# A graph network on one core: edge-feature products moved from the first pass over the edges into the second, with the addition made in PSUM

**Trace summary.** One profiled execution on the slowest core, in us unless ns is written; L12 is line 12 of the kernel. 1 busy time (PEld: TensorE's weight loads), 2 busy tenths in 40 slices (PEclk: granted clock), 3 DMA queues, 4 the chain that ended last, 5 costly groups with the idle time before them and its releaser, 6 DMA issues.

```text
span 8354.6 us, 181116 instructions
## 1 busy us (share of the span) xinstructions
PE 5559.1 (67%) x18689; PEld 4055.8 (49%) x18690; DVE 5179.0 (62%) x20419; ACT 1753.5 (21%) x7099; POOL 6000.8 (72%) x6306
## 2 busy tenths in 40 slices
PE   6678787787465565556736666666665777777775
PEld 4445455554344444444524555544444555555554
DVE  5555555655666666666665555555555777777777
ACT  1000000000222222222420111111113333333334
POOL 5777777777577777777437777777776777777774
PEclk7655555555555555555656666566665555555555
DMA  4433333333333333333222333333322222222222
GB/s 107 106 94 97 92 99 95 94 94 96 96 82 81 81 81 81 82 81 82 50 77 80 82 81 82 82 82 82 82 80 60 69 69 69 70 68 70 70 69 64
DMA packets 977759, 680.65 MB, mean 81 GB/s; under 512 B 749197, under 2 KB 849757, under 8 KB 977692
## 3 DMA queue, kind: packets, MB, share of 16 engines
q0 software_dynamic: 226320, 388.68, 19.2%
q10 hardware_dynamic: 579188, 256.12, 11.6%
q1 hardware_dynamic: 172184, 35.17, 2.1%
HBM read 564.19 MB, written 115.11 MB: 81 GB/s over the span
## 4 chain that ended last, share of the span: by engine, by line
POOL 53%; issue 26%; PE 6%; DMA 6%; DVE 4%; DVEq 2%; ACT 1%; POOLq 1%; SPq 1%; ACTq 0%
POOL gathered_rows L629 40%; POOL R L629 13%; PE PS L753 3%; DMA R<-table,staged_index 3%; DMA gathered_rows<-table,staged_index 2%; DVEq L1345 1%; DVEq L1353 1%; PE PS L741 1%; SPq L534 0%; DVE R L1440 0%; PE PS L727 0%; POOLq L627 0%; DVE work L1365 0%; PE PS L723 0%; ACT R L1197 0%
## 5 line engine op out<-in xcount | busy, mean ns | idle before, releaser
L629 POOL DMA_INDIRECT gathered_rows<-table,staged_index x4689 | 4460.2, 951 | 1694.9 <-issue 1387.2
L753 PE MATMUL PS<-gathered_rows,work 128*128 x6656 | 2106.7, 465 | 1132.9 <-DVE work L1365 536.0
L753 PEld LDWEIGHTS PS<-gathered_rows,work 128*128 128x128 f32 x6656 | 1590.2, 298 | 1910.1 <-issue 1874.4
L629 POOL DMA_INDIRECT R<-table,staged_index x1563 | 1484.2, 950 | 524.3 <-issue 451.7
L753 PE MATMUL PS<-work 128*128 128x96 f32 x3328 | 1171.4, 475 | 799.9 <-ACT work L1053 792.2
L817 PE MATMUL PS<-gathered_rows,work 128*128 128x98 f32 x3328 | 1170.8, 472 | 472.8 <-ACT gathered_rows L1182 387.4
L753 PEld LDWEIGHTS PS<-work 128*128 128x128 f32 x3328 | 834.0, 311 | 1137.5 <-ACT work L1053 1087.8
L1388 DVE TENSOR_TENSOR R<-R,PS 128x96 f32 (+1 forms) x3328 | 1012.4, 304 | 455.6 <-PE PS L753 348.6
L1365 DVE TENSOR_SCALAR work<-iota,dst_in_block 128x128 f32<-128x128 f32 x3328 | 993.5, 299 | 402.3 <-issue 392.4
L817 PEld LDWEIGHTS PS<-gathered_rows,work 128*128 128x128 f32 x3328 | 856.5, 318 | 644.8 <-ACT gathered_rows L1182 413.6
L1380 DVE TENSOR_TENSOR work<-gathered_rows,R 128x96 f32<-128x96 f32 x1664 | 434.4, 261 | 673.0 <-ACTq L980 649.1
(11 more groups left out here) (356 smaller groups left out, 3831.1 us busy)
## 6 DMA issues: line engine op xcount, KB each, us to landing
edge_products<-R ACTq DMA_DIRECT2D x416, 192.0 KB
R<-edge_products ACTq DMA_DIRECT2D x1664, 48.0 KB
gathered_rows<-table,staged_index POOLq DMA_INDIRECT x4689
R<-dst_rows_of_step ACTq DMA_DIRECT2D x208, 256.0 KB
R<-in_eaT ACTq DMA_DIRECT2D x416, 64.0 KB
R<-table,staged_index POOLq DMA_INDIRECT x1563
staged_index<-src_of_tile SPq DMA_DIRECT2D x588, 4.0 KB
table<-R SPq DMA_DIRECT2D x7, 1344.0 KB, 10.0
```

Of the source, the lines that this page charges most:

```text
L629: pool.indirect_dma_start(ering[L][:, k % SLOTS[L], 0:W], None, tab[L], bass.IndirectOffsetOnAxis(ap=ib[:, k % COLS:k % COLS + 1], axis=0) ...
L753: pe.matmul(PS[:, k % 4, 0:W], sel[:, k % 4, :], rhs, start=True, stop=True).then_inc(summed[L], 1)
```

**Timings so far.**

| | before |
|---|---|
| time, median of 3 runs | 8365.18 us |
| time of the profiled execution | 8356.49 us |
| span of the profile | 8354.6 us |
| PE busy | 5559.1 us (67%) |
| PE weight loads (PEld) | 4055.8 us (49%) |
| VectorE (DVE) busy | 5179.0 us (62%) |
| ScalarE (ACT) busy | 1753.5 us (21%) |
| GpSimd (POOL) busy | 6000.8 us (72%) |
| moved by DMA | 680.65 MB |
| mean granted TensorE clock | 0.551 |

**Task.**

```python
def layer1(x, src, dst, edge_attr, We, be, W1, b1, W2, b2, gamma, beta):
    msg = relu(x[src] + edge_attr @ We + be)      # edge_attr: 200000 x 32, We: 32 x 96
    aggr = segment_sum(msg, dst, num_segments=x.shape[0])
    h = relu((x + aggr) @ W1 + b1) @ W2 + b2
    return relu(batchnorm(h) * gamma + beta)

h = relu(layernorm(x)); x = x + layer0(h, edge_weight, ...)
h = relu(layernorm(x)); x = x + layer1(h, ...)
h = relu(layernorm(x)); x = x + layer2(h, ...)   # softmax aggregation
h = relu(layernorm(x)); x = x + layer3(h, ...)   # attention, tanh
```

**Change tried.** The products of edge features are made in the second pass, for each step. The features of the step's tile (32 rows and a row of ones) are loaded; PE multiplies the identity by the gathered rows into a PSUM bank and adds to it the product of features and weights (with the bias as 33rd row); ScalarE rectifies from PSUM. The products, additions and stores of the first pass, the reads of the stored products and the addition on VectorE in the second pass are gone. PE's own sum of a step comes two steps after its pre-message.

```diff
-        ee_dram = nc.dram_tensor("edge_products", (TR + 1, P, D), F32).ap()
...
+        eat = R[0:DE + 1, M0:M0 + RING * P].rearrange("p (k e) -> p k e", e=P)
...
 # PE
-                def edge_products(g, k):
-                    if k % 4 == 0:
-                        q = k // 4
-                        pe.wait_ge(eaq_in[q], g * 16 + 16)
-                        pe.wait_ge(ee_ev, g * 4 + (q + 1))
-                        pe.matmul(PS[:, 4 + q % 2, 0:4 * D], eaq[:, q, :], wquad, start=True, stop=True).then_inc(ea_mm, 1)
+                def pre_message(g, k):
+                    if k % HALF == 0:
+                        load_slots(L, g, k)
+                    pe.wait_ge(step_ready, g * RING + (base + k + 1))
+                    pe.wait_ge(ea_in[k], g * 16 + 16)
+                    pe.wait_ge(msg_rdy, g * RING + (k + 1))
+                    pe.matmul(PS[:, 4 + k % 2, 0:D], ident[:, :], rows_of_slot(L, k, W), start=True, stop=False)
+                    pe.matmul(PS[:, 4 + k % 2, 0:D], eat[:, k, :], wed[:, :], start=False, stop=True).then_inc(pre_rdy, 1)
...
                     if L == 1:
-                        pe.wait_ge(msg_rdy, g * RING + (k + 1))
+                        pe.wait_ge(msg_rdy, g * RING + (k + 3))
...
-                    pipelined(pe, (0, edge_products), (0, sum_tile), pauses=...,
+                    pipelined(pe, (0, sum_tile), pauses=...,
                               jobs=((4, turn_own), (10, project_own)))
                 elif L == 1:
-                    pipelined(pe, (0, sum_tile))
+                    pipelined(pe, (0, pre_message), (2, sum_tile))
...
 # ScalarE
-            pipelined(act, (0, follow_steps(0)), (4, last_features), (4, store_edge_products),
+            pipelined(act, (0, follow_steps(0)),
...
-                act.activation(msg[:, k % 4, 0:D], pre[:, k % 4, 0:D], ACT.Relu).then_inc(msg_rdy, 1)
+                act.activation(msg[:, k % 4, 0:D], PS[:, 4 + k % 2, 0:D], ACT.Relu).then_inc(msg_rdy, 1)
...
-                act.dma_start(eer[:, k, :], ee_dram[bass.DynSlice(t, 1), :, :].rearrange("a e f -> (a e) f")).then_inc(ee_in[k], 16)
+                act.dma_start(eat[0:DE, k, :], eaT[bass.DynSlice(t - 1, 1), :, :].rearrange("a f e -> (a f) e")).then_inc(ea_in[k], 16)
...
 # VectorE
-                def edge_products(g, k):
-                    if k % 4 == 0:
-                        q = k // 4
-                        dve.wait_ge(ea_mm, g * 4 + (q + 1))
-                        dve.wait_ge(ee_out[q], g * 16 + 16)
-                        dve.tensor_tensor(est[:, q, :, :], PS[:, 4 + q % 2, 0:4 * D].rearrange("p (t f) -> p t f", t=4),
-                                          berow.unsqueeze(1).broadcast_to([P, 4, D]), ALU.add).then_inc(ee_ev, 1)
-
-                def pre_message(g, k):
-                    slot = dve.snap(slots[k], min_val=0, max_val=SLOTS[1] - 1)
-                    dve.wait_ge(step_ready, g * RING + (base + k + 1))
-                    dve.wait_ge(ee_in[k], g * 16 + 16)
-                    dve.tensor_tensor(pre[:, k % 4, 0:D], ering[1][:, bass.DynSlice(slot, 1), :].rearrange("p a f -> p (a f)"),
-                                      eer[:, k, :], ALU.add).then_inc(pre_rdy, 1)
...
-                    pipelined(dve, (0, one_hot), (0, pre_message), (3, add), load=load_blocks_and_slots)
+                    pipelined(dve, (0, one_hot), (3, add), load=load_blocks)
                 elif L == 0:
-                    pipelined(dve, (0, one_hot), (2, add), (2, edge_products), load=load_blocks,
+                    pipelined(dve, (0, one_hot), (2, add), load=load_blocks,
```

More of the change, by code:

```diff
@@ L120, in build @@
         last_row = R[0:1, TR:TR + SW]
[L121 to L125, removed]
+        eat = R[0:DE + 1, M0:M0 + RING * P].rearrange("p (k e) -> p k e", e=P)
+        squares_room = M0 + 4 * P
         work = sb("work", [P, 8 * D + 12 * P])
-        eer_room = R[:, M0 + 4 * P + 16 * D:M0 + 4 * P + 32 * D]
+        ended_room = R[:, M0 + 4 * P + 16 * D:M0 + 4 * P + 32 * D]
         count, step_at = R[:, D * NB:D * NB + SW], R[:, D * NB + SW:D * NB + 2 * SW]
-        reached, ended = work[:, 0:SW // 2].bitcast(BF16), eer_room[:, 0:SW // 2].bitcast(BF16)
+        reached, ended = work[:, 0:SW // 2].bitcast(BF16), ended_room[:, 0:SW // 2].bitcast(BF16)
         pairs = R[:, M0 + 4 * P + 37 * D:M0 + 4 * P + 37 * D + 8 * NB]
@@ L138, in build @@
         scaled = gathered[:, :].rearrange("p (k f) -> p k f", f=D + 2)
-        raw, msg, pre, sel = (work[:, i * 4 * P:(i + 1) * 4 * P].rearrange("p (r e) -> p r e", r=4) for i in range(4))
+        raw, msg, sel = (work[:, i * 4 * P:(i + 1) * 4 * P].rearrange("p (r e) -> p r e", r=4) for i in (0, 1, 3))
         bounds = work[0:RING, 0:2 * RW].rearrange("p (r e) -> p r e", r=2)
@@ L216, in build @@
         adr = sb("ad_rest", [P, NB])
+        wed = sb("edge_weights", [DE + 1, D])
         ends = sb("end_weights", [P, 2, NB])
@@ L252, in build @@
         s_src, src_f, src_t, src_c, s_idx = (sem(f"src_{n}") for n in ("loaded", "converted", "turned", "copied", "in_dram"))
-        wq_zero = sem("edge_weights_cleared")
         s_rows, s_tab = sem("step_rows_ready"), sem("step_rows_placed")
[L255 to L258, removed]
+        ea_in = [sem(f"edge_features_loaded{k}") for k in range(RING)]
         sel_rdy = sem("one_hot_ready")
         added = sem("block_added")
-        ea_mm = sem("edge_product_ready")
         pre_rdy = sem("pre_message_ready")
@@ L348, in squares @@
                 return A[:, cut(c), :]
-            at = M0 + 4 * P + c % 2 * 16 * D
+            at = squares_room + c % 2 * 16 * D
             return R[:, at:at + DU * D].rearrange("p (b f) -> p b f", f=D)
@@ L494, in _ @@
             sp.dma_start(erow[0], src.rearrange("(c p) e -> p c e", p=P).bitcast(F32)).then_inc(s_src, 16)
-            sp.dma_start(berow, be.rearrange("(a n) -> a n", a=1).broadcast_to([P, D])).then_inc(s_w, 16)
+            sp.dma_start(wed[0:DE, :], We).then_inc(s_w, 16)
+            sp.dma_start(wed[DE:DE + 1, :], be.rearrange("(a n) -> a n", a=1)).then_inc(s_w, 16)
             for t, s in ((w1, W1), (w2, W2), (w3, W3), (w4t, W4T)):
@@ L505, in _ @@
             sp.dma_start(bias_row[:, :], bias4.rearrange("(a n) -> a n", a=1).broadcast_to([P, D])).then_inc(s_w, 16)
-            sp.wait_ge(wq_zero, 1)
-            for i in range(4):
-                sp.dma_start(wquad[i * DE:(i + 1) * DE, i * D:(i + 1) * D], We).then_inc(s_w, 16)
             sp.wait_ge(s_rows, 1)
@@ L635, in _ @@
         def _(pe):
-            pe.sem_inc(ee_ev, 2)
+            pe.sem_inc(msg_rdy, 2)
             pe.sem_inc(d_tr, 4)
@@ L700, in _ @@
             turn_sets(lambda i: erow[2][:, i, :], (0, 1, 2, 3), s_pp)
-            pe.wait_ge(s_w, 16 * 17)
+            pe.wait_ge(s_w, 16 * 14)
             pe.wait_ge(s_dp, 4 + 2 * len(SETS))
@@ L774, in steps @@
                 if L == 0:
-                    pipelined(pe, (0, edge_products), (0, sum_tile), pauses=PAUSES(static_rows, order_blocks, order_tiles, order_steps),
+                    pipelined(pe, (0, sum_tile), pauses=PAUSES(static_rows, order_blocks, order_tiles, order_steps),
                               jobs=((4, turn_own), (10, project_own)))
                 elif L == 1:
-                    pipelined(pe, (0, sum_tile))
+                    pipelined(pe, (0, pre_message), (2, sum_tile))
                 else:
@@ L981, in follow_steps @@
                 return follow
[L983 to L987, removed]
-                if k % 4 == 0:
[L989 to L993, removed]
-                    q = k // 4
-                    act.wait_ge(ee_ev, g * 4 + (q + 3))
-                    act.dma_start(ee_dram[bass.DynSlice(g * RING + (4 * q + 1), 4), :, :].rearrange("t e f -> e t f"), est[:, q, :, :])\
-                        .then_inc(ee_out[q], 16)
             er = erow[1].bitcast(I32)
@@ L1032, in _ @@
             act.wait_ge(s_tab, 16 * 3)
-            for q in range(4):
-                act.sem_inc(ee_out[q], 16)
-                load_edge_features(0, q)
             for i, r in enumerate((block_of_step, t1_of_step, done_of_tile)):
                 act.dma_start(rows_dram[5 + i:6 + i, :], r).then_inc(s_rstored, 16)
-            def last_features(g, k):
-                if not (isinstance(g, int) and g == ITERS - 1):
-                    next_edge_features(g, k)
-            pipelined(act, (0, follow_steps(0)), (4, last_features), (4, store_edge_products),
+            pipelined(act, (0, follow_steps(0)),
                       pauses=((2, store_first_dst), (4, load_next_dst), (12, store_static_rows)), jobs=((1, stage_own),))
@@ L1052, in relu_message, with load_edge_features @@
                 act.wait_ge(pre_rdy, g * RING + (k + 1))
-                act.activation(msg[:, k % 4, 0:D], pre[:, k % 4, 0:D], ACT.Relu).then_inc(msg_rdy, 1)
+                act.activation(msg[:, k % 4, 0:D], PS[:, 4 + k % 2, 0:D], ACT.Relu).then_inc(msg_rdy, 1)
```

(17 more changed lines are left out.)

**After the run.** New time over old: 1.1756, so slower.

The kernel after the change took 9832.96 us (median of 4 runs, 9827.49 to 9834.27) against 8363.8 us before: 1.1756 times as long, 95% interval 1.1742 to 1.177.

A forecast was written before the change was run, and what follows sets the result against it. GpSimd's row gathers were taken to bound both passes; the first pass would save 5 to 10 us and the second keep its pace. So 8365 less about 10 gave 8355 us, range 8320 to 8650.

The forecast's parts named there:

- What bounds the kernel before: Both passes over the edges: GpSimd's row gathers set the pace, one every 1.25 us, leaving 1.17 us for a step.
- The first pass gains almost nothing: First pass: dropping products (610.8 us of PE), additions and stores gains only 5 to 10 us, since gathers set its pace.
- What six instructions cost at either clock: Second pass, per step: six matmul instructions take 1.77 us near 1.2 GHz, above 1.17 us, and 0.90 us at 2.4 GHz.
- PE falls behind, its clock rises, it catches up: Second pass: full PE brings the high clock; the ring of 32 gathered tiles, 40 us, hides the lag; pace is kept.
- The strongest way to the other side: Second pass: clock stays at 1.2 GHz, 1664 steps grow 0.60 us each, 1000 us, about 9365 us; slower overall 0.36.

**Why the prediction was wrong.**

The forecast was 8355 us, practically no change; measured were 9832.96 us against 8363.8 us, 17.6% slower.

**What bounds the kernel before: right.** The forecast took the gathers as the bound of both passes over the edges, one each 1.25 us, 1.17 us a step. The kernel before starts 80 per 100 us in both. After the change this still holds in the first pass, 161 per 200 us; in the second it holds no longer, 92 per 200 us.

**The first pass gains almost nothing: right in kind, too large in size.** 5 to 10 us were counted, and the second pass began 2.8 us earlier. Taking the products of features and weights, 610.8 us of PE's work, off this pass moved PE from 80% to 54% busy (windows at 700 us) and GpSimd's pace not at all.

**What six instructions cost at either clock: right in size, the first with some luck.** The forecast took 1.77 us at 1.2 GHz and 0.90 us at 2.4 GHz for the six instructions of a step from two windows of 10 us that it read as the dense stage. Measured were 1.77 us at a granted clock of 0.50, and, in a kernel with added real-valued work that brought the clock to 1.00, 0.97 us. But 16 of the 23 instructions in the first window, 4100 to 4110 us, were the second pass's own sums (L753), which is why 0.29 us each came so close. The dense stage itself, still at 0.50, does five instructions in 4113.06 - 4111.99 = 1.07 us, 0.21 us each, and would have given 1.28 us for six:

```profile
4111.99 0.42 PE L719 MATMUL PS<-ident,work 128*96 128x128 f32 x1
4112.20 0.64 PE L723 MATMUL PS<-work,w 96*96 96x128 f32 x2
4112.63 0.64 PE L727 MATMUL PS<-work,w 97*96 97x128 f32 x2
4113.06 0.42 PE L719 MATMUL PS<-ident,work 128*96 128x128 f32 x1
```

**"PE falls behind, its clock rises, it catches up": this step failed.** PE did fall behind, but the granted clock stayed at 0.50 over the whole second pass, and PE came to set its pace: three products a step at 1.2 GHz take 1.77 us where the gathers leave 1.17 us. This is the main cause. With the wait described below removed, PE was busy in 200 of 200 us, at 0.50, and the kernel still took 9338.13 us, 978 us more than before; 1664 steps of 1.77 us instead of 1.17 us are 998 us. Leaving out one of the three products as well, so that a step was 1.34 us, brought it to 8632.25 us. The forecast had inferred the rise from the dense stage of the kernel before, where the clock did rise while PE was full (windows of 2 us: length, then busy us of PE, PEld, DVE, ACT and POOL, clock, DMA share, GB/s):

```profile
4112.00:4114.00 2.00, 2.00 (x11) 1.99 (x10) 0.99 (x4) 1.13 (x6) 0.00 (x0) 0.50 0.00 0
4114.00:4116.00 2.00, 2.00 (x11) 1.98 (x10) 0.87 (x5) 1.34 (x6) 0.00 (x0) 0.50 0.00 0
4116.00:4118.00 2.00, 2.00 (x16) 1.61 (x14) 1.25 (x6) 1.65 (x9) 0.00 (x0) 0.98 0.01 4
```

PE is full in all three, and the clock is up in the last. In the second pass a full load did not do it: with the wait removed, PE was busy for 2700 of 2700 us (2200 to 4900 us) at 0.50.

**Why the clock stayed low is shown in part.** On top of the kernel without the wait, three added bfloat16 products of 128x512 a step whose result nobody reads, made of bits of an identity and of ones, left the clock at 0.50 (11381.73 us); three of the same shapes made of node features brought it to 1.00 (9099.79 us). So for these added products it was not how much is multiplied but what; beside the values only the way one operand is read differed (one stretch of 512 columns, not twice the same 256), and no run parts the two. For the change's own three products the cause stays open: no run changed their operands. One operand of the sum is a one-hot matrix and one of the addition is the identity, nearly all zeros, and that these zeros hold the clock down is a guess, and two things speak against it. In the dense stage the clock rises although one product of three, L719 above, has the identity as an operand. And in the third pass of the kernel before, where PE in this stretch runs nothing but sums with a one-hot operand, as float32 products of 192 columns of gathered rows, the clock is high for part of the time with PE busy 50% to 60% (windows of 5 us, same columns):

```profile
4420.00:4425.00 5.00, 3.01 (x8) 2.12 (x8) 3.46 (x13) 0.00 (x0) 3.78 (x5) 0.67 0.29 79
4425.00:4430.00 5.00, 2.53 (x8) 1.49 (x8) 1.55 (x6) 0.00 (x0) 3.78 (x5) 0.67 0.29 80
```

The sums of the second pass before the change, with 96 columns of rectified messages, ran at 0.50 with PE busy 58%. A one-hot operand alone therefore does not keep the clock down; the width of 96 columns, the values of the other operand and the 33 rows of the features' product were not told apart.

The Trainium skill, page "TensorE: Matmul & The Clock Gate", Part 1, says that the chip sets this clock by how busy PE has been. By that rule the second pass would have run at 2.4 GHz and kept the gathers' pace. The measurement decides against it here: 200 busy us of 200 at a granted clock of 0.50 in the kernel without the wait. The same page says of another limiter of the clock, one for several busy cores, that operands of all zeros or all ones do not trip it, and advises random data for measurements; that limiter is not seen in these runs of one core, whose constant operands ran at the lower clock and not at the higher, but the advice fits them.

**A wait that the forecast did not price.** The forecast named waits only as a reason for a low clock. ScalarE tells PE that the next four tiles have arrived, and does so behind the rectification and the load of features of the step before. Once that rectification itself waits for PE, PE stands still at the end of every four steps: 0.77 us idle in the stretch read, and 1.07 us lost with the slower start of the next product. With that signal moved one step earlier, and nothing else, the kernel went from 9832.96 to 9338.13 us: 495 us, about a third of the loss of 1469 us. The other two thirds, 978 us, are PE's work at 1.2 GHz.

**The strongest way to the other side** was named: a clock held at 1.2 GHz, 0.60 us a step, 9365 us. It is what happened, within 27 us of the kernel without the wait. Its reason was that waits and products of 96 columns leave PE too idle; a PE without any gap stayed at 0.50, so idleness was not the reason, while the part of the 96 columns is open. And the wait came on top.

**What to carry to other kernels.**

Work may be moved onto an engine with idle time only up to the pace of the one that bounds the stage, and for TensorE this is to be counted at the clock that this stage's own rows show: the second pass ran at 0.50 before, and three products at that clock are 1.77 us against 1.17 us. Don't borrow the high clock from a stage with other products, even if PE will be as full. When an engine that works in order both serves and signals, look at what stands ahead of the signal: here moving one signal by one step was worth 495 us.

**What the runs showed of the hardware.**

- A PE with no gap at all can stay at 1.2 GHz: 200 busy us in windows of 200, clock 0.50, in the second pass with one, two or three added products of constants a step, and with none.
- Two kernels with the same sequence of matmuls of the same shapes ran at different granted clocks: 0.50 with three added products of constants a step, 1.00 with three of node features, a step of 3.00 or 1.62 us. The constants were also read in another pattern, twice the same 256 columns. Added work made the kernel faster, 9099.79 us with it against 9338.13 us without.
- A PE that is far from full can have the high clock part of the time: 0.67 at 3.01 and 2.53 busy us of 5, in sums with a one-hot operand and 192 columns.
- At 1.2 GHz a float32 product with 33 rows takes as long as one with 128 rows (0.67 us each, the product of features and weights and the sum), while the product with the identity as weights, behind the sum, takes 0.43 us; its weight load starts while the sum still runs. That fits the same page of the Trainium skill, Part 2, "Step-by-step: what each phase is for": weight loads are pulled ahead of running products. Why the other two do not gain by it, these runs do not show.
